# A layered kernel's GpSimd queue: shorter constant fills, earlier roots, splits and sums moved, four norms in halves

## The chip, the cores and the metric

The kernel runs on one core of a Trainium2 chip. The metric is the device time of one execution in microseconds; the number quoted is the median of three runs. Beside it stands one execution taken by the hardware profiler, and all rows of a trace come from that one. Engines are named as in the profile: PE is TensorE, DVE is VectorE, ACT is ScalarE, POOL is GpSimd and SP is SyncE, which issues the DMAs.

## What is computed

The reference is a small language-model tower over 2 sequences of 1024 tokens with 128 features:

```python
h = tok(x)                            # embedding, and a projected STFT of the one-hot tokens
h = h + attn0(layernorm(h))           # 8 heads of 64, causal, with its own residual
h = h + ffn0(layernorm(h))            # rfft, in-projection, router, 8 experts of 512, irfft, norm, residual
h = h + attn1(layernorm(h))           # softmax(x x^T) x, no weights
h = h + ffn1(layernorm(h))            # 8 experts, given indices and weights
```

`layernorm` subtracts the mean over the features and divides by the square root of the variance plus 1e-5. `ffn0` ends with a layer norm with gain and bias, and adds its own input. So a residual of that layer is the sum of `h`, of the normalised `h`, and of the bias `ln_b`.

## The kernel before, in words

Rows of tokens lie on 128 partitions, 16 tiles of 128 tokens, eight for each sequence (batch). Each engine has its own program, in an order written out by hand, and the engines meet at semaphores; nothing is planned at run time. The products that need full precision are made of three products of rounded parts: each operand is split into a high part and a low part (`product3`, L1254).

*Start (up to 66 us).* SP issues the loads in one queue: five for the token tables (`ids_loaded`), four more for the token stage (`tok_loaded`), then the attention's weights (`attn_loaded`, `w_head_loaded`), then 14 for the Fourier and expert stages (`fourier_loaded`, L464 to L470). VectorE compares frames with the vocabulary (L891), TensorE transforms them (L1241), projects them (L1245) and selects the rows for each token (L1250), ScalarE copies them into `h` (L755). GpSimd meanwhile writes constants: memsets (L566 to L590), and for each of three sets of head buffers four fills, made by the helper `fill` (L580) as an addition of two broadcast columns: rows 64 to 128 of `query_lm` and of `key_h1`, and then four rows at 64 and four at 96 of `key_h1`, which hold -1 so that a product subtracts the row maxima. It then splits the weights of the value projection (L616, L618) and of the first head (L611, L613), and takes the first two sets of inverse roots.

*A layer norm* is made by three helpers. `statistics` (L901) on VectorE: eight `bn_stats`, eight `bn_aggr`, one addition of epsilon for the variance of the eight tiles. `inverse_roots` (L602) on GpSimd: a power of -1/2 of 8 columns. `normalise` (L912) on VectorE: eight subtractions with multiplication. Norms have numbers: 0 and 1 are the two batches ahead of the first attention, 2 and 3 ahead of the Fourier layer, 4 and 6 the ones at its end, 5 and 7 ahead of the second attention, 8 ahead of the last layer. After the first norm, TensorE turns the tiles (`turn_rows`, L1260), ScalarE copies them rounded (`features_down`), VectorE takes the low parts (`low_features`, L918), and TensorE projects (`project`, L1289).

*Heads (66 to 296 us).* Eight heads for each of two batches, sixteen passes, each with TensorE, VectorE and ScalarE in a fixed interlacing. GpSimd masks, and splits the weights of the next head.

*Entry of the Fourier layer (296 to 386 us).* TensorE turns the heads' outputs and projects them, tile after tile (L1418, L1428); after each four tiles VectorE adds the residual (L1071). Then for each batch in turn: statistics, root, normalise, and `fold` (L1026), a tree of sums over the eight tiles, after which TensorE transforms (`transform`, L1435), the copies of the spectrum follow (`spectrum`, L428), and the input projection (L1451) in three parts with high (ScalarE, L820) and low parts (VectorE, `low_in`, L1043). GpSimd, at that time: splits w1 of the first two experts (L652, L654), takes roots 2 and 3, fills pads, splits w2 of the first two experts (`split_w2`, L656), sums the residual `base` of all 16 tiles in two additions (L719, L721), and, once the router's gap is there, takes a power for the gates (L723). In the code that order is

```python
            inverse_roots(2, 0)
            inverse_roots(3, 1)
            fill(h_hi[:, NF:FT * P], slice(0, P), zero, FT * P - NF).then_inc(pad_cleared, 1)
...
            for n in range(2):
                split_w2(n)
            pool.wait_ge(ln_ready, 2 * NT)
            pool.wait_ge(fourier_loaded, FOURIER_LOADS * 16)
            pool.tensor_tensor(base[:], h[:], ln[:], ALU.add).then_inc(base_f_ready, 1)
```

*Expert layer (386 to 453 us).* For each of eight experts, TensorE projects up and down in three column parts (`expert_steps`), ScalarE applies GELU, VectorE takes low parts (L1066) and scales the output (L1091). GpSimd's `split_and_add` (L683) splits w1 of the expert after the next, adds the scaled output's first part (L677), splits w2 of the next expert, and adds the other two parts. The result is transformed back, normalised, and the residual `base` is added (`add_back`, L1184), from which norms 5 and 7 start the second attention.

## Time and profile before

| what | us |
|---|---|
| median of 3 runs | 637.44 (636.62 to 637.56) |
| the profiled execution's own time | 636.17 |
| span in its trace | 634.5 |
| TensorE busy in the span | 556.7 |
| VectorE busy | 405.5 |
| ScalarE busy | 322.2 |
| GpSimd busy | 227.9 |

The span runs from the first instruction to the end of the last. A busy TensorE is one with a matmul in flight, not one at its peak. GpSimd is the least busy of the four over the whole span, but it is nearly always busy in the first tenth of it, and again around the middle. The granted clock of TensorE is given in shares of full speed: 1.00 is 2.4 GHz and 0.50 is 1.2 GHz; a number between them is a stretch with both.

### The profile page before, as it was taken

Reading aid. Unit: us, or ns where it says so; the run is one execution under the profiler, and the core shown is the slowest. Engines: PE = TensorE matmul, PEld = TensorE weight load, DVE = VectorE, ACT = ScalarE, POOL = GpSimd, SP = SyncE. Lnnn points to the kernel's source line nnn. Section 1 sums busy time; section 2 is a strip of 40 time slices with the busy share of each in tenths; the row PEclk is TensorE's granted clock in tenths of the full one; section 3 lists DMA queues with packets and bytes.
Section 4 is the critical chain, followed back from the end, with each engine's and each line's share of the span. In section 5 each row is a group of like instructions: output and inputs, shape, how many; then the busy total and the mean of one; then the engine's idle time right before and its main releaser. Section 6 shows DMA issues by size and latency. Waiting matters only on the chain.

```text
span 634.5 us, 12624 instructions
## 1 busy us (share of the span) xinstructions
PE 556.7 (88%) x4907; PEld 470.1 (74%) x4907; DVE 405.5 (64%) x1104; ACT 322.2 (51%) x626; POOL 227.9 (36%) x302
## 2 busy tenths in 40 slices
PE   3457799999999999988955799999928999999996
PEld 1446588877888888768935788999925899788885
DVE  2445767777777777641588668777589533666564
ACT  3135545455444454442422477888205443877873
POOL 9972121221212121113164218566512110357562
PEclk9859899999999999999986899999977999999999
DMA  5215644555544445600000133224000000442411
GB/s 157 93 34 136 139 105 102 126 127 129 128 107 106 101 100 114 156 1 2 2 2 0 41 94 130 86 76 145 11 0 1 1 1 17 121 130 67 119 48 33
DMA packets 29359, 48.97 MB, mean 77 GB/s; under 512 B 5201, under 2 KB 18457, under 8 KB 29250
## 3 DMA queue, kind: packets, MB, share of 16 engines
q1 hardware_dynamic: 29300, 48.17, 29.5%
q8 instruction: 39, 0.64, 0.4%
q14 instruction: 20, 0.16, 0.1%
HBM read 21.87 MB, written 1.12 MB: 36 GB/s over the span
## 4 chain that ended last, share of the span: by engine, by line
PE 72%; DVE 13%; POOL 8%; issue 4%; ACT 3%; POOLq 0%; DVEq 0%; ACTq 0%
PE bank L1352 12%; PE bank L1256 11%; PE bank L1258 10%; PE bank L1257 10%; PE bank L1311 7%; PE bank L1337 6%; PE bank L1338 5%; PE bank L1604 4%; POOL arena_r L580 4%; DVE ln L915 2%; PE bank L1428 1%; POOL rstd L606 1%; DVE stats L904 1%; POOL arena L677 1%; PE bank L1321 1%
## 5 line engine op out<-in xcount | busy, mean ns | idle before, releaser
L1066 DVE TENSOR_TENSOR arena_r<-bank,arena_r 128x342 fp32r<-128x342 f32 (+1 forms) x160 | 93.1, 585 | 57.0 <-ACT arena_r L838 54.9
L955 DVE CUSTOM_DVE_ANT_0 arena<-bank,arena 128x128 f32<-128x128 f32 (+3 forms) x128 | 62.9, 491 | 33.4 <-PE bank L1311 20.0
L1311 PE MATMUL bank<-arena_r 128*128 128x512 f32 (+1 forms) x192 | 76.7, 400 | 2.3 <-DVE max_part L957 1.3
L790 ACT ACTIVATE arena<-bank 128x512 f32<-128x512 f32 (+3 forms) x120 | 55.1, 470 | 44.8 <-PE bank L1338 43.3
L838 ACT CAST arena_r<-bank 128x342 fp32r<-128x342 f32 (+1 forms) x136 | 69.7, 512 | 4.3
L1337 PE MATMUL bank<-arena_r 128*128 128x512 f32 x192 | 69.5, 362 | 2.5 <-ACT arena L790 1.6
L1338 PE MATMUL bank<-arena_r 128*128 128x512 f32 x192 | 66.7, 347 | 0.0
L634 POOL TENSOR_SCALAR_AFFINE_SELECT arena<-arena 128x128 f32<-128x128 f32 x88 | 25.9, 295 | 109.2 <-ACT arena L790 106.1
L834 ACT ACTIVATE bank<-bank,b 128x342 f32<-128x342 f32 x96 | 50.5, 526 | 17.9 <-PE bank L1258 17.9
L957 DVE TENSOR_REDUCE max_part<-bank 128x1 f32<-128x512 f32 x64 | 44.1, 689 | 20.5 <-PE bank L1311 20.0
L1256 PE MATMUL bank<-arena_r,qk_lo 128*128 128x342 f32 (+1 forms) x160 | 56.2, 351 | 0.0
L1258 PE MATMUL bank<-arena_r,qk_lo 128*128 128x342 f32 (+1 forms) x160 | 56.0, 350 | 0.0
L1257 PE MATMUL bank<-arena_r 128*128 128x342 f32 (+1 forms) x160 | 55.6, 348 | 0.0
L1311 PEld LDWEIGHTS bank<-arena_r 128*128 128x128 f32 x192 | 36.1, 188 | 19.8 <-DVE max_cols L955 6.8
L677 POOL TENSOR_TENSOR arena<-arena 128x342 f32<-128x342 f32 (+1 forms) x35 | 36.6, 1045 | 37.5 <-DVE arena L1091 37.4
L1352 PE MATMUL bank<-arena 128*64 128x66 f32 x1344 | 48.7, 224 | 1.2 <-POOL h L634 1.2
L1352 PEld LDWEIGHTS bank<-arena 128*64 128x64 f32 x1344 | 43.3, 138 | 7.2 <-issue 4.7
L834 ACT ACTIVATE bank<-bank 128x512 f32<-128x512 f32 x64 | 37.8, 591 | 20.4 <-PE bank L1258 20.4
L1337 PEld LDWEIGHTS bank<-arena_r 128*128 128x128 f32 x192 | 36.3, 189 | 10.5 <-ACT arena L790 3.4
L606 POOL TENSOR_TENSOR rstd<-var_eps,minus_half 128x8 f32<-128x8 f32 x9 | 14.8, 1651 | 73.6 <-DVE var_eps L910 73.6
L776 ACT ACTIVATE arena<-bank,b_heads 128x512 fp32r<-128x512 f32 x32 | 22.1, 690 | 36.9 <-PE bank L1258 35.3
L1256 PE MATMUL bank<-arena_r,w_hi 128*128 128x342 f32 x96 | 32.8, 341 | 7.5 <-DVE arena_r L1048 6.4
(208 smaller groups left out, 1308.9 us busy)
## 6 DMA issues: line engine op xcount, KB each, us to landing
arena_r<-arena SPq DMA_DIRECT2D x80, 256.0 KB, 4.6
arena<-gates_f SPq DMA_DIRECT2D x8, 576.0 KB, 4.4
arena_r<-qk_lo SPq DMA_DIRECT2D x16, 256.0 KB, 5.4
w<-in_w_f SPq DMA_DIRECT2D x16, 256.0 KB, 4.0
w<-in_w_g SPq DMA_DIRECT2D x16, 256.0 KB, 4.8
arena<-gates_g SPq DMA_DIRECT2D x8, 512.0 KB, 4.4
inverse<-in_inverse SPq DMA_DIRECT2D x1, 896.0 KB
fwd_pair<-in_fwd_pair SPq DMA_DIRECT2D x1, 768.0 KB
```

The costliest lines, as they stand in the source:

```text
L790: act.activation(probs(n, c), st[c % 2][:, before:before + width], ACT.Exp, scale=DK ** -0.5).then_inc(probs_ready, 1)
L834: act.activation(values, values, ACT.Gelu, **bias).then_inc(hidden_ready[layer], 1)
L838: act.copy(hid_hi[layer][:, c, first:first + n], values).then_inc(hid_hi_ready[layer], 1)
L955: dve.tensor_tensor_reduce(masked_rows[:, 0:width], sm[m % 2][:, 0:width], mask_w[:, HALF - width:], 1.0, -3.0e38, ALU.add, ALU.max, to).t ...
L1066: dve.tensor_tensor(hid_lo[layer][:, c, first:first + n], values, high, ALU.subtract).then_inc(hid_lo_ready[layer], 1)
L1256: pe.matmul(to, left[0], right[1], start=start, stop=False)
L1257: pe.matmul(to, left[1], right[0], start=False, stop=False)
L1258: return pe.matmul(to, left[0], right[0], start=False, stop=stop)
L1311: pe.matmul(sm[m % 2][:, 0:cols], query_hh[b][:, P * j:P * (j + 1)], key_hl[b][:, HALF * c:HALF * c + cols], start=True, stop=True).then_i ...
L1337: pe.matmul(to, key_h1[b][:, keys], query_lm[b][:, queries], start=True, stop=False)
L1338: pe.matmul(to, key_hl[b][:, keys], query_hh[b][:, queries], start=False, stop=True).then_inc(scores_done, 1)
L1352: mm = pe.matmul(pv[half][rows:rows + DK, VW * (j % QT):VW * (j % QT + 1)], probs(n, c, at + rows, DK), v_all[:, b * TB + i, hd // 2, VW * ...
```

## The change

1. SP: the first three loads get a semaphore of their own, `seen_loaded`, and VectorE's first comparison waits for these alone. Ahead of the 14 Fourier loads SP waits for the four token loads.
2. GpSimd's fills: rows 64 to 128 of `key_h1` are filled from a column that holds -1 in its eight rows and 0 elsewhere, so a set has two fills. The third set is filled behind the weight splits.
3. VectorE, start: the low parts of batch 0 come ahead of the normalisation of batch 1.
4. GpSimd, entry of the Fourier layer: the two w2 splits come ahead of roots 2 and 3, behind a wait for the last scores of the heads; the residual sums leave this place and come as four pairs, of four tiles each, at the end of `split_and_add` for experts 1 to 4 of the first expert layer. The power for the gates comes ahead of two waits.
5. Norms 2, 3, 5 and 7 are made in halves of four tiles: statistics, variance, root and normalisation for each. At the entry of the Fourier layer VectorE's order is written out anew, with the halves between the four residual additions.

```diff
 C8 = float(np.sqrt(0.5))
-POOL_CONSTS = 15
+POOL_CONSTS = 17
+SET_CONSTS = 11
+HALVED = (2, 3, 5, 7)
 FAST = 256
...
+        def norms_before(n):
+            return n + sum(m < n for m in HALVED)
+        def norm_parts(n):
+            return (range(0, QT), range(QT, TB)) if n in HALVED else (range(TB),)
         def part_order(layer, e):
...
         def _(sp):
-            sp.dma_start(frames_i, a["ids_frames"]).then_inc(ids_loaded, 16)
-            sp.dma_start(vocab_row[:], a["vocab_row"]).then_inc(ids_loaded, 16)
-            sp.dma_start(dft64, a["dft64"]).then_inc(ids_loaded, 16)
+            sp.dma_start(frames_i, a["ids_frames"]).then_inc(seen_loaded, 16)
+            sp.dma_start(vocab_row[:], a["vocab_row"]).then_inc(seen_loaded, 16)
+            sp.dma_start(dft64, a["dft64"]).then_inc(seen_loaded, 16)
             sp.dma_start(ids_i, a["ids_bcast"]).then_inc(ids_loaded, 16)
...
             sp.dma_start(b_heads[:], a["b_qk"]).then_inc(attn_loaded, 16)
+            sp.wait_ge(tok_loaded, 4 * 16)
             for to, name in ((fwd_single[:], "fwd_single"), (fwd_pair[:], "fwd_pair"), (inverse[:], "inverse"),
...
             pool.wait_ge(pool_const, 1)
-            pool.memset(minus_one[:], -1.0).then_inc(pool_const, 1)
+            pool.memset(max_rows_col[:], 0.0).then_inc(pool_const, 1)
+            pool.wait_ge(pool_const, 2)
+            for at in MAX_AT:
+                pool.memset(max_rows_col[at:at + QT, :], -1.0).then_inc(pool_const, 1)
+            pool.wait_ge(pool_const, 4)
             for i in range(2):
...
                     pool.memset(v_all[:, b * TB:(b + 1) * TB, :, first:first + 2], 1.0).then_inc(pool_const, 1)
-            for i in range(SETS):
-                pool.wait_ge(pool_const, 2 * i + 9)
+            def fill_set(i):
+                pool.wait_ge(pool_const, SET_CONSTS + 2 * i)
                 fill(query_lm[i], slice(DK, P), zero, L).then_inc(pool_const, 1)
-                fill(key_h1[i], slice(DK, P), zero, L).then_inc(pool_const, 1)
-                pool.wait_ge(pool_const, 2 * i + 11)
-                for at in MAX_AT:
-                    fill(key_h1[i], slice(at, at + QT), minus_one, L).then_inc(ones_ready, 1)
-                pool.wait_ge(ones_ready, 2 * i + 2)
-            pool.wait_ge(pool_const, POOL_CONSTS)
+                fill(key_h1[i], slice(DK, P), max_rows_col, L).then_inc(pool_const, 1)
+            fill_set(0)
+            fill_set(1)
+            pool.wait_ge(pool_const, SET_CONSTS + 4)
...
-                pool.wait_ge(var_ready, n + 1)
-                tiles = slice(b * TB, (b + 1) * TB)
-                pool.tensor_tensor(rstd[:, tiles], var_eps[:, tiles], minus_half[:, tiles], ALU.pow).then_inc(rstd_ready, 1)
+                for i, part in enumerate(norm_parts(n)):
+                    pool.wait_ge(var_ready, norms_before(n) + i + 1)
+                    tiles = slice(b * TB + part.start, b * TB + part.stop)
+                    pool.tensor_tensor(rstd[:, tiles], var_eps[:, tiles], minus_half[:, tiles], ALU.pow).then_inc(rstd_ready, 1)
...
             split_head()
+            pool.wait_ge(w_head_split, 2)
+            fill_set(2)
+            pool.wait_ge(pool_const, POOL_CONSTS)
             inverse_roots(0, 0)
...
                     pool.tensor_copy(to, out_g[n % 2][:, 0:width]).then_inc(acc_added[layer], 1)
+            def residual_base(i):
+                tiles = slice(QT * i, QT * (i + 1))
+                pool.tensor_tensor(base[:, tiles], h[:, tiles], ln[:, tiles], ALU.add).then_inc(base_f_ready, 1)
+                pool.wait_ge(base_f_ready, 2 * i + 1)
+                pool.tensor_tensor(base[:, tiles], base[:, tiles], ln_b[:].unsqueeze(1).broadcast_to([P, QT, D]), ALU.add).then_inc(base_f_ready, 1)
...
                         add_out(layer, e * K + k)
+                if layer == 0 and 1 <= e <= NT // QT:
+                    residual_base(e - 1)
...
-            inverse_roots(2, 0)
-            inverse_roots(3, 1)
+            pool.wait_ge(scores_done, HEADS * NS)
+            for n in range(2):
+                split_w2(n)
             fill(h_hi[:, NF:FT * P], slice(0, P), zero, FT * P - NF).then_inc(pad_cleared, 1)
...
             pool.wait_ge(pad_cleared, 4)
-            for n in range(2):
-                split_w2(n)
+            inverse_roots(2, 0)
+            inverse_roots(3, 1)
+            pool.wait_ge(gap_ready, 1)
+            pool.tensor_tensor(odds[:], euler[:], gap[:], ALU.pow).then_inc(odds_ready, 1)
             pool.wait_ge(ln_ready, 2 * NT)
             pool.wait_ge(fourier_loaded, FOURIER_LOADS * 16)
-            pool.tensor_tensor(base[:], h[:], ln[:], ALU.add).then_inc(base_f_ready, 1)
-            pool.wait_ge(base_f_ready, 1)
-            pool.tensor_tensor(base[:], base[:], ln_b[:].unsqueeze(1).broadcast_to([P, NT, D]), ALU.add).then_inc(base_f_ready, 1)
-            pool.wait_ge(gap_ready, 1)
-            pool.tensor_tensor(odds[:], euler[:], gap[:], ALU.pow).then_inc(odds_ready, 1)
...
         def _(dve):
-            dve.wait_ge(ids_loaded, 5 * 16)
+            dve.wait_ge(seen_loaded, 3 * 16)
             dve.tensor_tensor(seen, frames_i.unsqueeze(1).broadcast_to([N_FFT, VOCAB, NFR]), vocab_row[:].unsqueeze(2).broadcast_to([N_FFT, VOCAB, NFR]), ALU.is_equal).then_inc(seen_ready, 1)
+            dve.wait_ge(ids_loaded, 2 * 16)
             dve.wait_ge(tok_cleared, 3)
...
+            def tile_statistics(n, b, part, rows=h):
+                for i in part:
+                    dve.bn_stats(stats[:, b * TB + i, :], rows[:, b * TB + i, :]).then_inc(stats_done, 1)
+                for i in part:
+                    dve.wait_ge(stats_done, TB * n + i + 1)
+                    dve.bn_aggr(mv[:, b * TB + i, :], stats[:, b * TB + i, :]).then_inc(mean_done, 1)
+                dve.wait_ge(mean_done, TB * n + part.stop)
+                tiles = slice(b * TB + part.start, b * TB + part.stop)
+                dve.tensor_scalar(var_eps[:, tiles], mv[:, tiles, 1], LN_EPS, None, ALU.add).then_inc(var_ready, 1)
             def statistics(n, b, rows=h):
-                for t in range(b * TB, (b + 1) * TB):
-                    dve.bn_stats(stats[:, t, :], rows[:, t, :]).then_inc(stats_done, 1)
-                for i, t in enumerate(range(b * TB, (b + 1) * TB)):
-                    dve.wait_ge(stats_done, TB * n + i + 1)
-                    dve.bn_aggr(mv[:, t, :], stats[:, t, :]).then_inc(mean_done, 1)
-                dve.wait_ge(mean_done, TB * (n + 1))
-                tiles = slice(b * TB, (b + 1) * TB)
-                dve.tensor_scalar(var_eps[:, tiles], mv[:, tiles, 1], LN_EPS, None, ALU.add).then_inc(var_ready, 1)
+                for part in norm_parts(n):
+                    tile_statistics(n, b, part, rows)
+            def normalise_part(n, b, i):
+                dve.wait_ge(rstd_ready, norms_before(n) + i + 1)
+                for k in norm_parts(n)[i]:
+                    t = b * TB + k
+                    dve.tensor_scalar(ln[:, t, :], h[:, t, :], mv[:, t, 0:1], rstd[:, t:t + 1], ALU.subtract, ALU.mult).then_inc(ln_ready, 1)
             def normalise(n, b):
-                dve.wait_ge(rstd_ready, n + 1)
-                for t in range(b * TB, (b + 1) * TB):
-                    dve.tensor_scalar(ln[:, t, :], h[:, t, :], mv[:, t, 0:1], rstd[:, t:t + 1], ALU.subtract, ALU.mult).then_inc(ln_ready, 1)
+                for i in range(len(norm_parts(n))):
+                    normalise_part(n, b, i)
...
             normalise(0, 0)
+            low_features(0, 0)
             normalise(1, 1)
-            low_features(0, 0)
...
-            for b in range(B):
-                for i in range(2 * b, 2 * b + 2):
-                    dve.wait_ge(out_done, 4 * i + 4)
-                    dve.tensor_tensor(h[:, 4 * i:4 * i + 4, :], bank[4 + i].rearrange("p (t d) -> p t d", d=D), base[:, 4 * i:4 * i + 4, :], ALU.add).then_inc(h_ready, 1)
-                dve.wait_ge(h_ready, 6 + 2 * b)
-                statistics(2 + b, b)
-                normalise(2 + b, b)
-                if b == 1:
-                    low_in(0)
-                fold(b)
+            def residual(i):
+                dve.wait_ge(out_done, 4 * i + 4)
+                dve.tensor_tensor(h[:, 4 * i:4 * i + 4, :], bank[4 + i].rearrange("p (t d) -> p t d", d=D), base[:, 4 * i:4 * i + 4, :], ALU.add).then_inc(h_ready, 1)
+                dve.wait_ge(h_ready, 5 + i)
+            first, second = norm_parts(2)
+            residual(0)
+            tile_statistics(2, 0, first)
+            normalise_part(2, 0, 0)
+            residual(1)
+            tile_statistics(2, 0, second)
+            normalise_part(2, 0, 1)
+            residual(2)
+            tile_statistics(3, 1, first)
+            fold(0)
+            residual(3)
+            normalise_part(3, 1, 0)
+            tile_statistics(3, 1, second)
+            normalise_part(3, 1, 1)
+            low_in(0)
+            fold(1)
             hidden_low(0, 0, 0)
...
                     dve.scalar_tensor_tensor(out=ot[:, t, :], in0=ot[:, t, :], scalar=mv[:, t, 0:1], in1=ln_g[:], op0=ALU.subtract, op1=ALU.mult).then_inc(ot_scaled, 1)
-                dve.wait_ge(rstd_ready, n + 1)
-                dve.wait_ge(base_f_ready, 2)
+                dve.wait_ge(rstd_ready, norms_before(n) + 1)
+                dve.wait_ge(base_f_ready, 2 * NT // QT)
                 for t in tiles:
```

## Rows read from the trace of the kernel before

**Rows 1.** The page's chain that ended last, by engine and line.

```profile
PE bank L1352 12%; PE bank L1256 11%; PE bank L1258 10%; PE bank L1257 10%; PE bank L1311 7%; PE bank L1337 6%; PE bank L1338 5%; PE bank L1604 4%; POOL arena_r L580 4%; DVE ln L915 2%; PE bank L1428 1%; POOL rstd L606 1%; DVE stats L904 1%; POOL arena L677 1%; PE bank L1321 1%
```

**Rows 2.** Timeline of GpSimd, first 40 us: start, duration, line, op, tiles.

```profile
6.37 4.91 POOL L580 TENSOR_TENSOR arena_r<-zero 64x1024 fp32r<-64x1024 f32 x2
11.36 4.22 POOL L580 TENSOR_TENSOR arena_r<-minus_one,zero 4x1024 fp32r<-4x1024 f32 x2
15.65 3.75 POOL L580 TENSOR_TENSOR arena_r<-zero 64x1024 fp32r<-64x1024 f32 x2
...
31.15 0.61 POOL L616 CAST w_hi<-arena 128x512 fp32r<-128x512 f32 x1
...
33.95 3.27 POOL L606 TENSOR_TENSOR rstd<-var_eps,minus_half 128x8 f32<-128x8 f32 x2
```

**Rows 3.** Timeline of VectorE, first 41 us and the attention's output.

```profile
21.69 1.64 DVE L904 BATCH_NORM_STATS2 stats<-h 128x6 f32<-128x128 f32 x8 [4.47 <-ACT h L755]
...
23.91 1.42 DVE L910 TENSOR_SCALAR var_eps<-mv 128x8 f32<-128x8 f32 x1
...
35.64 4.19 DVE L915 TENSOR_SCALAR ln<-h,mv,rstd 128x128 f32<-128x128 f32 x16 [6.49 <-POOL rstd L606]
...
302.53 0.69 DVE L1071 TENSOR_TENSOR h<-bank,base 128x512 f32<-128x512 f32 x1 [5.29 <-PE bank L1428]
```

**Rows 4.** Timeline of TensorE, first 41 us.

```profile
14.66 2.26 PE L1245 MATMUL bank<-arena 33*34 33x39 f32 x32 [4.08 <-DMA arena<-in_upsample]
...
40.58 0.77 PE L1256 MATMUL bank<-ln_lo,w_head_hi 128*128 128x512 f32 x1 [2.27 <-DVE ln_lo L924]
```

**Rows 5.** Chain in order of time, 296 to 350 us: start, duration, what.

```profile
307.78 0.70 DVE h L1071
...
314.85 0.69 DVE arena L1030
...
318.67 1.21 DVE h L1071 x2
...
324.05 6.06 DVE ln L915 x8
330.12 0.66 DVE arena_r L1048
330.77 4.51 DVE arena L1030
...
342.88 0.77 PE bank L1438 x2
...
349.46 0.70 PE bank L1451 x2
```

**Rows 6.** Timeline of GpSimd, entry of the Fourier layer.

```profile
330.19 4.55 POOL L719 TENSOR_TENSOR base<-h,ln 128x2048 f32<-128x2048 f32 x1 [0.16 <-DVE ln L915]
```

**Rows 7.** DMA issues, first 60 us: transfer, count, KB, us to landing.

```profile
b_heads<-in_b_qk SPq DMA_DIRECT2D x1, 4.0 KB, 6.9
```

**Rows 8.** Timeline of SP, first 75 us and the end of the heads.

```profile
10.58 0.43 SPq L463 DMA_DIRECT2D b_heads<-in_b_qk  x1
...
262.15 0.43 SPq L500 DMA_DIRECT2D w<-in_w_f  x1
```

**Rows 9.** By stretch: span, PE, PEld, DVE, ACT, POOL, granted clock, DMA, GB/s.

```profile
92.35:106.50 14.15, 14.15 (x191) 11.45 (x193) 10.60 (x30) 7.00 (x15) 2.38 (x9) 1.00 0.49 113
...
343.00:350.00 7.00, 6.48 (x18) 5.06 (x19) 3.67 (x11) 0.00 (x0) 0.00 (x0) 0.60 0.00 0
```

**Rows 10.** Timeline of GpSimd inside the first expert layer.

```profile
401.30 0.93 POOL L677 TENSOR_TENSOR arena<-arena 128x342 f32<-128x342 f32 x1 [2.95 <-DVE arena L1091]
```

**Rows 11.** Timeline, third stage's norms of the first batch.

```profile
467.86 2.18 DVE L1188 SCALAR_TENSOR_TENSOR arena<-arena,mv,ln_g 128x128 f32<-128x128 f32 x8
468.03 1.68 POOL L606 TENSOR_TENSOR rstd<-var_eps,minus_half 128x8 f32<-128x8 f32 x1 [9.16 <-DVE var_eps L910]
...
476.32 2.14 DVE L915 TENSOR_SCALAR ln<-h,mv,rstd 128x128 f32<-128x128 f32 x8 [1.75 <-POOL rstd L606]
```

4 lines of the change are left out of this document (2 added, 2 removed).

## The prediction, made before the changed kernel ran

> **What bounds the kernel now.** I read the page's chain of waits first, because it says which engine's work the end hangs on. Most of it is TensorE, but one GpSimd line, the fills of L580, holds a share that no matmul shares with it [rows 1]. So I went to the two places where the chain leaves TensorE: the first 41 us, and the stretch from the attention's output to the expert layer.
>
> In the first 41 us, GpSimd's timeline shows three sets of fills, one after the other. Each set has two fills of 64 rows and two of 4 rows, and the 4-row pair costs about as much as the 64-row pair (4.22 against 4.91; 3.75 in a later set) [rows 2]. Only at 31.15 come the weight splits, at 33.95 the two roots. VectorE began its first statistics at 21.69 and has both batches' variances long before, but starts to normalise at 35.64 [rows 3]. TensorE's first projection waits for that until 40.58 [rows 4].
>
> In the second stretch, the chain by time goes through VectorE. Eight normalisations take 6.06 us, where sixteen took 4.19 at the start [rows 3]; the first fold, 0.69 in the first batch, takes 4.51 in the second, and the next one does alike [rows 5]. GpSimd's residual sum of 128x2048 starts at 330.19 and takes 4.55 [rows 6], a second one follows: each fold ends just after one of them. Two engines' SBUF-to-SBUF work runs in turn here, not side by side.
>
> **The change part by part.**
>
> *Start, GpSimd.* The six 4-row fills go, two per set; three memsets of one column come, for which I allow 0.3. Fills begin at 6.7; two sets (4.91 + 3.75) end at 15.4; the splits take 33.95 - 31.15 = 2.8 [rows 2], to 18.2. They wait for the attention loads: the last takes 6.9 to land [rows 7] from its issue at 10.58 [rows 8], so 17.5. I expect it earlier, as the Fourier loads now stand behind a wait; at worst the splits end at 20.3. The third set (3.75) ends at 22.0, at worst 24.05.
>
> *Start, loads.* The first comparison on VectorE waits for three loads, not five, and SP holds 14 Fourier loads until the token loads have landed. Today TensorE idles 4.08 us for the upsampling table until 14.66 [rows 4]; the Fourier loads are issued from 11.0 on and share its engines. The gain lies between 0 and 4.1; I take 1.3, since they can slow only the last third of that table's way, nearer the low end. Behind SP's new wait stand tables that TensorE first reads after 318.67 [rows 5] and the head moves, which need the first projection: nobody waits.
>
> *Start, VectorE.* Statistics begin at 21.69 - 1.3 = 20.4. One batch takes 2.2 (21.69 to 23.91), and 0.2 for the variance, which took 1.42 beside a fill [rows 3]. GpSimd gets the first variance at 22.8, and its root (1.65) ends at 24.5; VectorE ends the second batch at 25.2 and normalises then, not at 35.64: 10.4. The low halves of the first batch now stand ahead of the second batch's normalisation. Before, 4.94 us lay between the start of normalising and the first projection [rows 3, 4]; of it 4.19 for sixteen tiles and 0.75 behind them; now it is 2.1 for eight tiles and an estimated 1.0 (those 0.75 and a short wait for the first half's copy): 3.1. That gives 1.8. What is moved behind is the second batch's normalisation (2.1); its reader is TensorE after eight value projections, so that cover holds; the first low halves of the queries wait for it on VectorE, and still come 1.7 earlier than now. First projection at 28.3: **12.3 us**. Bounds: 11.0 with loads as now, 13.8 where the table lands at once and GpSimd's fills bound.
>
> *Entry of the expert layer.* The splits of w2 go to GpSimd's idle time after the last scores; their loads were issued by 262.15 [rows 8], some 30 us before. SP's next w2 load waits for these splits and only moves ahead. With splits and sums gone, nothing of GpSimd's stands beside VectorE's second batch but roots. In the new order: second quarter's residual at 307.78, four statistics (1.3), root, four normalisations, done near 312. VectorE then waits for the third quarter's output at 313.1 (the quarters come 5.3 apart: 302.53 [rows 3], 307.78 [rows 5]), takes residual and half statistics to 315.2, and only then folds batch 0 (314.85 before): 0.35 late, and TensorE's first transform with it. The fold takes 318.67 - 314.85 = 3.8 [rows 5], to 319.0. Residual, four normalisations, statistics, root and four more end by 325; the low part of the first input projection (0.66 in the row at 330.12 [rows 5], which waits for the projection, 0.35 later than before and by my estimate near 325.7) ends at 326.4. TensorE's first up projections start there, 4.5 earlier. Fold 1 ends at 326.4 + 3.8 = 330.2, and the second transform starts at 330.3 instead of 342.88: 12.6. From there to the next input projection (349.46) took 6.6, at a granted clock of 0.60 [rows 5, 9], between the levels of 1.2 GHz (0.50) and 2.4 GHz (1.00), because TensorE had idled. Without that idle time the products halve to 3.3, and VectorE's low halves and spectrum copies, now the later ones, make it 4.2: 2.4. Together **15.0 us**. If the clock is granted at 1.2 GHz all the same, 12 remain.
>
> *Residual sums.* Four pairs of 128x512 now follow experts 1 to 4. A pair is a quarter of two sums like that of 4.55 [rows 6]: 2.3 us. In an expert's 11.3 us GpSimd waits 2.95 ahead of one addition [rows 10], so the pair fits, moves the next splits by under 2 us, and its cost is nothing. If that cover were gone, 4 x 2.3 = 9.2.
>
> *Halved norms of the third stage.* VectorE idles 1.75 for the root at 476.32 [rows 11]. A root of 4 columns costs between 0.83 and 1.65; I take 1.2, and it runs beside the other half's work. Left are some 0.3 of waiting and 0.25 for extra instructions: **1.2 us** (0.4 to 1.5). For the second batch nobody waits.
>
> *A rule against it.* Halving puts roots beside VectorE's folds and normalisations. A root of 1.68 ran beside eight two-input instructions of VectorE, and these took 2.18 together, 0.27 each [rows 11], no more than the normalisations at the start: roots cost VectorE nothing. The Trainium skill, page "SBUF — State Buffer", section "Who interferes with whom", states that a VectorE instruction with two SBUF inputs and a GpSimd instruction that reads SBUF exclude each other for the whole instruction. The folds bear that out, the root's rows do not; by the rule the sum below would be 3 us smaller. I go by the root's own rows.
>
> **The sum.** 12.3 + 15.0 + 1.2 = 28.5. Against the profiled execution's span of 634.5 that is 606.0. Its own time was 636.17, 1.27 under the median of the three runs, so the median stands 2.94 over the span: 608.9, say 609.
>
> **The rivals.**
>
> *The clock stays low at the entry.* For it: gaps remain between TensorE's pieces there. Against: the longest comes to some 1.6 us by the times above, where TensorE stood idle through all of the slow normalisation. Then 3 us are lost: 612.
>
> *The start gains less.* Loads land as now, GpSimd ends late: 11.0, and 610.5; if fills beside VectorE's work run slow too, 612.
>
> *The root excludes VectorE's folds and normalisations,* about twice 1.65 on the path: 612. The page above states it; the rows speak against it.
>
> *GpSimd becomes the bound of the expert layer.* Each pair lands ahead of the next expert's split, addition and second split. It decides once more than the idle time per expert is used: at most 9.2, so 618. Against: 2.95 of idle time ahead of one addition alone.
>
> *Slower than before.* One lever is big enough: TensorE's clock in the 16 heads. They would have to enter with another rhythm, with gaps that cost the grant. A head takes 14.15 us, all of it TensorE [rows 9], so half the clock costs up to 14 us each; from three heads on (42 against 28.5) the kernel is slower, about 651. Against: inside the loop nothing is changed.
>
> **How the numbers follow.** Forecast 0.62, its own range 606 to 612; low clock 0.12; weak start 0.10; exclusion 0.06; GpSimd bound 0.05; slower 0.02; the remaining 0.03 is more gain than summed (a warmer clock at the first projection). The range from 605 to 615 takes in all but GpSimd's bound, the slower case and the tails, some 0.15. About 0.2% is what a measurement of this kernel can tell from no change. Faster by more than that 0.97; within it 0.01, where costs happen to cancel the gain; slower 0.02.
>
> **What would show it.** In the changed profile: L580's share of the chain gone; first normalisation near 25 and first projection near 28; folds of batch 1 at 0.7 each; second transform some 25 us earlier than now in absolute time; GpSimd's waits ahead of L677 shorter for four experts with TensorE unbroken there. Wrong would be: normalisation waiting for GpSimd's third set, a fold longer than 1.5 us, TensorE waiting for w2, or head periods other than now.

## The result and the profile after

The changed kernel takes **609.04 us** (median of 4 runs, 608.0 to 610.35), the kernel before beside it 637.03 (636.55 to 637.56, 4 runs): a ratio of 0.9564, 95% interval 0.9548 to 0.9581. The profiled execution took 608.0, its span is 606.3. Forecast were 609 and a span of 606.0. One of run 3's six executions further down took 644.34 at a granted clock of 0.83, where the others had 0.97 to 0.98, so its median is that of the other five.

Where the time went is read best from one table: the moments at which TensorE begins a stage, from the timelines of the profiled executions (us). "Heads end" is the first turn of the heads' outputs behind the last weighing, "T1" and "T2" the transforms of the two batches, "in 2" the second batch's input projection, "back" the inverse transform at the end of the expert layer, "third" the first product of the third stage, which begins with the second attention.

| kernel | first projection | heads end | T1 | T2 | in 2 | back | third | span |
|---|---|---|---|---|---|---|---|---|
| before | 40.58 | 295.94 | 318.82 | 342.88 | 349.46 | 456.91 | 480.39 | 634.5 |
| after | 28.75 | 283.89 | 307.00 | 318.12 | 322.29 | 429.91 | 451.97 | 606.3 |

Differences of one column between the rows give what had been gained by then: 11.83, 12.05, 11.82, 24.76, 27.17, 27.00, 28.42, and 28.2 at the end. So the start gave 12.05, the entry of the Fourier layer 27.17 - 12.05 = 15.12, the third stage 28.42 - 27.00 = 1.42, and the rest took back 0.4.

**The start.** The chain in order of time, first 45 us (start, duration, what), where before it ran through the fills [rows 1]:

```profile
4.89 9.00 DMA arena<-in_upsample
...
14.02 2.27 PE bank L1295 x32
...
25.86 2.04 DVE ln L948 x8
...
34.22 6.71 DMA arena_r<-qk_lo
...
41.07 0.35 PE bank L1361
```

No fill is in it. It now goes through the transfer of the upsampling table (9.00 us), the 32 small products of L1295, which I call the encoder, VectorE, and, ahead of the first score rows, the key rows' transfer. GpSimd's timeline of the same stretch, to hold against [rows 2]:

```profile
11.94 1.89 POOL L591 TENSOR_TENSOR arena_r<-zero 64x1024 fp32r<-64x1024 f32 x1
...
16.87 0.61 POOL L631 CAST w_hi<-arena 128x512 fp32r<-128x512 f32 x1 [1.19 <-DMA b_heads<-in_b_qk]
...
21.64 1.89 POOL L591 TENSOR_TENSOR arena_r<-max_rows_col,zero 64x1024 fp32r<-64x1024 f32 x1
23.71 1.65 POOL L621 TENSOR_TENSOR rstd<-var_eps,minus_half 128x8 f32<-128x8 f32 x1 [0.17 <-DVE var_eps L936]
```

The first root starts at 23.71, 10.2 us earlier, and waits 0.17: the third set of fills ends at 23.53, the variance comes at 23.57. Both are on time for each other, so neither could have come much earlier alone. VectorE and TensorE, to hold against [rows 3, 4]:

```profile
25.77 2.13 DVE L948 TENSOR_SCALAR ln<-h,mv,rstd 128x128 f32<-128x128 f32 x8
27.91 0.69 DVE L962 TENSOR_TENSOR ln_lo<-bank,ln_hi 128x512 fp32r<-128x512 f32 x1
```

```profile
14.02 2.26 PE L1295 MATMUL bank<-arena 33*34 33x39 f32 x32 [5.27 <-DMA arena<-in_upsample]
...
28.75 0.77 PE L1306 MATMUL bank<-ln_lo,w_head_hi 128*128 128x512 f32 x1 [0.35 <-DVE ln_lo L962]
```

**The entry of the Fourier layer.** VectorE's timeline: the first two folds of batch 0, the last normalisations, the first fold of batch 1, which had taken 4.51 [rows 5]:

```profile
303.04 0.69 DVE L1068 TENSOR_TENSOR arena<-ln 128x512 f32<-128x512 f32 x1
303.64 0.68 DVE L1069 TENSOR_TENSOR arena<-ln 128x512 f32<-128x512 f32 x1
...
310.99 1.12 DVE L948 TENSOR_SCALAR ln<-h,mv,rstd 128x128 f32<-128x128 f32 x4 [1.12 <-POOL rstd L621]
...
314.15 0.68 DVE L1068 TENSOR_TENSOR arena<-ln 128x512 f32<-128x512 f32 x1
```

GpSimd's timeline: a root beside these two folds, one with nothing beside it, a residual pair, the wait ahead of an addition in an expert that has a pair behind it and in one that has none (2.95 before [rows 10]), a root of the third stage:

```profile
303.21 1.38 POOL L621 TENSOR_TENSOR rstd<-var_eps,minus_half 128x4 f32<-128x4 f32 x1 [4.31 <-DVE var_eps L936]
309.95 1.01 POOL L621 TENSOR_TENSOR rstd<-var_eps,minus_half 128x4 f32<-128x4 f32 x1 [5.36 <-DVE var_eps L936]
...
363.46 1.28 POOL L704 TENSOR_TENSOR base<-h,ln 128x512 f32<-128x512 f32 x1
364.82 1.29 POOL L706 TENSOR_TENSOR base<-base,ln_b 128x512 f32<-128x512 f32 x1
...
374.28 0.93 POOL L695 TENSOR_TENSOR arena<-arena 128x342 f32<-128x342 f32 x1 [1.77 <-DVE arena L1141]
...
419.56 0.92 POOL L695 TENSOR_TENSOR arena<-arena 128x342 f32<-128x342 f32 x1 [2.92 <-DVE arena L1141]
...
446.60 1.01 POOL L621 TENSOR_TENSOR rstd<-var_eps,minus_half 128x4 f32<-128x4 f32 x1 [3.90 <-DVE var_eps L936]
```

The table of windows (start:end, length, busy times of PE, PEld, DVE, ACT, POOL, then the granted clock, DMA share, GB/s) shows the granted clock at 1.00, which is 2.4 GHz, through the entry, where it was 0.60 ahead of the second input projection [rows 9], and TensorE without a gap for 55.7 us of the expert layer:

```profile
307.00:314.40 7.40, 5.28 (x21) 3.35 (x21) 4.83 (x20) 2.31 (x7) 1.01 (x1) 1.00 0.00 1
314.40:318.30 3.90, 3.90 (x29) 3.90 (x30) 3.83 (x13) 3.05 (x6) 0.00 (x0) 1.00 0.02 4
318.30:322.30 4.00, 3.10 (x17) 2.44 (x16) 3.51 (x11) 1.36 (x4) 0.00 (x0) 1.00 0.00 0
...
369.30:425.00 55.70, 55.70 (x356) 55.56 (x355) 42.26 (x88) 43.79 (x98) 41.87 (x41) 1.00 0.28 92
```

### The profile page after: what moved, and what is told of

Its sections match the earlier page's. It is cut to its first block, busy times and chain, and to the rows that moved or that the text cites. A ratio compares the mean times of both kernels' runs of the same rounds, so it can differ in the third digit from the quotient of the medians.

```text
span 606.3 us, 12637 instructions
## 1 busy us (share of the span) xinstructions
PE 553.3 (91%) x4907; PEld 466.6 (77%) x4907; DVE 390.9 (64%) x1108; ACT 321.9 (53%) x626; POOL 218.8 (36%) x308
## 3 DMA queue, kind: packets, MB, share of 16 engines
HBM read 21.87 MB, written 1.12 MB: 38 GB/s over the span
## 4 chain that ended last, share of the span: by engine, by line
PE 74%; DVE 10%; ACT 5%; issue 4%; DMA 3%; POOL 3%; SPq 0%; POOLq 0%; DVEq 0%; ACTq 0%
PE bank L1402 12%; PE bank L1306 10%; PE bank L1308 10%; PE bank L1307 10%; PE bank L1361 8%; PE bank L1387 6%; PE bank L1388 5%; PE bank L1654 4%; PE bank L1478 2%; DMA arena<-in_upsample 1%; ACT arena_r L863 1%; ACT bank L859 1%; DVE stats L930 1%; DMA arena_r<-qk_lo 1%; POOL arena L695 1%
## 5 line engine op out<-in xcount | busy, mean ns | idle before, releaser
L1307 PE MATMUL bank<-arena_r 128*128 128x342 f32 (+1 forms) x160 | 55.7, 348 | 0.0
L1361 PEld LDWEIGHTS bank<-arena_r 128*128 128x128 f32 x192 | 36.4, 190 | 20.2 <-DVE max_cols L993 6.8
L1387 PEld LDWEIGHTS bank<-arena_r 128*128 128x128 f32 x192 | 36.4, 190 | 9.9 <-ACT arena L815 2.7
L621 POOL TENSOR_TENSOR rstd<-var_eps,minus_half 128x4 f32<-128x4 f32 (+1 forms) x13 | 16.9, 1299 | 66.6 <-DVE var_eps L936 66.6
L1388 PEld LDWEIGHTS bank<-arena_r 128*128 128x128 f32 x192 | 36.4, 190 | 4.0
```

Of the source, the lines that this page charges most:

```text
L1307: pe.matmul(to, left[1], right[0], start=False, stop=False)
L1361: pe.matmul(sm[m % 2][:, 0:cols], query_hh[b][:, P * j:P * (j + 1)], key_hl[b][:, HALF * c:HALF * c + cols], start=True, stop=True).then_i ...
L1387: pe.matmul(to, key_h1[b][:, keys], query_lm[b][:, queries], start=True, stop=False)
L1388: pe.matmul(to, key_hl[b][:, keys], query_hh[b][:, queries], start=False, stop=True).then_inc(scores_done, 1)
```

## The experiments

Each kernel is the changed one with the edit shown. Times are medians, ratios go to the kernel before, which ran beside each group. The changed kernel's own median was 609.04 (ratio 0.9564), and 608.82 when run again (0.9575). Stage starts of the profiled executions, read as in the table above:

| run | first projection | heads end | T1 | T2 | in 2 | back | third | span | median |
|---|---|---|---|---|---|---|---|---|---|
| old fills | 38.97 | 293.49 | 316.60 | 327.72 | 331.90 | 439.52 | 461.59 | 615.0 | 616.82 |
| third set first | 29.36 | 283.91 | 307.03 | 318.14 | 322.32 | 431.44 | 453.50 | 607.8 | 609.42 |
| loads not held | 29.01 | 283.57 | 306.69 | 317.81 | 321.99 | 429.63 | 451.70 | 606.0 | 608.2 |
| low halves after | 31.48 | 286.87 | 309.99 | 321.10 | 325.28 | 433.88 | 455.94 | 609.6 | 610.64 |
| sums back | 29.07 | 284.63 | 307.74 | 325.60 | 332.21 | 439.68 | 461.73 | 616.0 | 616.83 |
| splits back | 29.54 | 285.50 | 308.62 | 323.79 | 330.56 | 438.16 | 460.21 | 614.5 | 613.69 |
| whole norms | 28.57 | 283.05 | 306.06 | 319.56 | 323.37 | 431.95 | 455.41 | 609.7 | 611.52 |
| sums twice | 29.05 | 283.48 | 306.59 | 317.70 | 321.88 | 434.96 | 457.01 | 611.3 | 613.58 |
| encoder first | 28.56 | 284.06 | 307.18 | 318.30 | 322.48 | 430.80 | 452.86 | 606.8 | 608.46 |
| roots first | 25.96 | 282.09 | 305.20 | 316.32 | 320.50 | 428.45 | 450.51 | 604.8 | 606.65 |
| changed again | 28.60 | 282.94 | 306.06 | 317.17 | 321.35 | 428.95 | 451.01 | 604.5 | 608.82 |
| third set last | 26.38 | 281.50 | 304.61 | 315.73 | 319.91 | 427.56 | 449.63 | 603.1 | 605.77 |

Executions of one kernel differ by up to 4.9 us (whole norms: 610.17 to 615.1; changed again: 606.19 to 609.88). So under 1 us a median decides little, and what counts is the length of the stage that was edited. A profile is one of these executions, so its span can differ from the median by as much.

**1. The old fills, and all three sets ahead of the splits.**

```diff
-                fill(key_h1[i], slice(DK, P), max_rows_col, L).then_inc(pool_const, 1)
+                fill(key_h1[i], slice(DK, P), zero, L).then_inc(pool_const, 1)
+                for at in MAX_AT:
+                    fill(key_h1[i], slice(at, at + QT), max_rows_col, L).then_inc(ones_ready, 1)
...
+            fill_set(2)
             pool.wait_ge(pool_const, POOL_CONSTS)
```

> The changed kernel with GpSimd's old start alone: four fills a set (two of 64 rows, two of 4 rows) and all three sets ahead of the weight splits and the first roots; the order on VectorE, the held Fourier loads, the expert layer and the norms stay as changed. Theory: the 4-row fills and the third set held the first roots, so GpSimd ends its fills near 31 and the first normalisation goes back from 25.8 to about 35.5 us; the first projection from 28.75 to about 38.6; the kernel loses 9.5 to 10.5 us (near 619 where the changed kernel had 609.0). Rival (the start gained through the loads and VectorE's order): the loss is under 4 us.

Measured: 616.82, ratio 0.9682 (0.9656 to 0.9707). The first projection is 10.22 later, the heads' end 9.60, the median 7.8, under the range expected. From the start of the third stage to the end this profile has 153.4, the changed kernel's 154.3, and the changed kernel run again 153.5; so 0.9 of the shortfall is scatter in a stretch that was not edited. GpSimd's and TensorE's timelines of this run:

```profile
27.43 3.85 POOL L592 TENSOR_TENSOR arena_r<-max_rows_col,zero 4x1024 fp32r<-4x1024 f32 x2
...
34.14 3.27 POOL L627 TENSOR_TENSOR rstd<-var_eps,minus_half 128x8 f32<-128x8 f32 x2
```

```profile
36.23 2.27 PE L1322 MATMUL bank<-ident,ln 128*128 128x128 f32 x8 [12.53 <-DVE ln L951]
...
38.97 0.77 PE L1309 MATMUL bank<-ln_lo,w_head_hi 128*128 128x512 f32 x1 [0.47 <-DVE ln_lo L965]
```

Two fills of 4 rows take 3.85, as long as two of 64 rows (3.74). The roots stand behind all twelve fills and the splits, and VectorE waits for them; so the rival (under 4) falls.

**2. The third set ahead of the splits.**

```diff
             fill_set(1)
-            pool.wait_ge(pool_const, SET_CONSTS + 4)
+            fill_set(2)
+            pool.wait_ge(pool_const, POOL_CONSTS)
```

> The changed kernel with the short fills, but the third set back ahead of the weight splits. Theory: the splits stood waiting for the attention loads (1.19 us on GpSimd), so the place of the third set is worth next to nothing: GpSimd is through with both near 22.5 to 23.5 either way, the first variance comes at 23.6, and the time moves by under 0.3 us. Rival (only the later third set lets the roots come at once): first normalisation 2 to 4 us later, the same on the time.

Measured: 609.42, ratio 0.9547 (0.9522 to 0.9573), the heads' end at 283.91 against 283.89. The splits started at 19.56 without a wait, and the first root at 23.60 waited for its variance. The set's new place brought nothing. Runs 1 and 2 have the same place for it and differ by the fills alone, so the fewer fills are what counts.

**3. The Fourier loads not held.**

```diff
-            sp.wait_ge(tok_loaded, 4 * 16)
```

> The changed kernel with the 14 Fourier loads issued at once, as before the change, not held until the token loads have landed. The prediction put a gain of 1.3 us (0 to 4.1) on the earlier upsampling table. The changed kernel's trace shows the encoder's matmuls at 14.02 where they stood at 14.66, so the theory now is: they go back to about 14.6 and the kernel loses about 0.6 us; and the attention loads (the last one) land later, by up to 2 us, which GpSimd's splits wait for, still ahead of the first variance. Rival (the table's landing is its own affair, other loads do not touch it): 14.0 stays and the time moves by under 0.2.

Measured: 608.2, ratio 0.9555 (0.9527 to 0.9583). The encoder's matmuls start at 14.18, inside the 13.83 to 14.54 of the nine profiles that hold the loads and keep the encoder's wait, and the table's transfer took 9.16 us from its issue, where with the loads held it took 9.00 in the changed kernel and 9.52 in run 6. The rival holds: no effect of the loads on the table can be told from the scatter. The 0.64 between 14.66 [rows 4] and 14.02 is about as much as such executions differ anyway (0.71).

**4. The low halves behind the second normalisation.**

```diff
-            low_features(0, 0)
             normalise(1, 1)
+            low_features(0, 0)
```

> The changed kernel with VectorE's old order at the start: the second batch's eight normalisations ahead of the first batch's low halves. The prediction put 1.8 us on this order. Theory: the first projection goes from 28.75 to about 30.7, by 1.9; but the first score rows wait for key rows that a DMA carries, and those for low halves that stand behind both pieces of VectorE's work in either order, so only about 1.3 us reach the end. Rival: all of it is hidden behind that DMA, 0.

Measured: 610.64, ratio 0.9586 (0.9564 to 0.9608): 1.6 to 1.8 over the changed kernel's two medians. In the profile the first projection is 2.73 later, of which 0.21 is a later encoder and 0.5 a wait of VectorE for the token products, so about 2.0 are the order's. Most of it reaches the end. The intervals overlap, but each of the five times (610.45 and more) lies above all ten of the changed kernel (610.35 and less); so the rival falls, and the key rows' transfer hides less than expected.

**5. The residual sums back at the entry.**

```diff
-                if layer == 0 and 1 <= e <= NT // QT:
-                    residual_base(e - 1)
...
             pool.wait_ge(fourier_loaded, FOURIER_LOADS * 16)
+            pool.tensor_tensor(base[:], h[:], ln[:], ALU.add).then_inc(base_f_ready, 1)
+            pool.wait_ge(base_f_ready, 1)
+            pool.tensor_tensor(base[:], base[:], ln_b[:].unsqueeze(1).broadcast_to([P, NT, D]), ALU.add).then_inc(base_f_ready, 1)
```

> The changed kernel with the two residual sums of 128x2048 back at the entry of the expert layer, right behind the roots, in place of the four pairs of 128x512 after experts 1 to 4; the w2 splits stay early and the norms stay in halves. Theory (SBUF-to-SBUF work of GpSimd and VectorE runs in turn): the sums start near 312, each of the two folds of the second batch (0.68 now) ends just after one of them, near 316.7 and 321.4; the second transform goes from 318.1 to about 324; TensorE has idled by then and is granted 1.2 GHz for it, some 2.4 more: 8.4 us lost in all (6 if the clock holds), near 617. Rival (the sums only held up GpSimd's own next work): folds stay at 0.7 and the loss is under 1 us.

Measured: 616.83, ratio 0.9686 (0.9662 to 0.9709), 7.8 over. GpSimd's, then VectorE's timeline of this run, and the windows ahead of T2 and from T2 to the second input projection:

```profile
312.92 4.55 POOL L745 TENSOR_TENSOR base<-h,ln 128x2048 f32<-128x2048 f32 x1 [1.23 <-DVE ln L949]
317.54 4.83 POOL L747 TENSOR_TENSOR base<-base,ln_b 128x2048 f32<-128x2048 f32 x1
```

```profile
314.88 3.13 DVE L1069 TENSOR_TENSOR arena<-ln 128x512 f32<-128x512 f32 x1
317.94 4.98 DVE L1070 TENSOR_TENSOR arena<-ln 128x512 f32<-128x512 f32 x1
```

```profile
318.30:322.30 4.00, 0.65 (x6) 0.56 (x6) 4.00 (x1) 2.07 (x5) 4.00 (x1) 0.85 0.00 0
325.60:332.20 6.60, 6.10 (x16) 4.69 (x16) 3.79 (x11) 0.00 (x0) 0.00 (x0) 0.56 0.00 0
```

The sums end at 317.47 and 322.37, the folds at 318.01 and 322.92, 0.55 behind each. From T1 to T2 are 17.86 where the changed kernel has 11.12, from T2 to the second input projection 6.61 where it has 4.17: 6.7 by the folds, and 2.4 by TensorE's clock, which is 0.56 after its idle time. Both terms of the theory are there.

**6. The w2 splits back behind the last roots.**

```diff
-            for n in range(2):
-                split_w2(n)
...
             inverse_roots(3, 1)
+            for n in range(2):
+                split_w2(n)
```

> The changed kernel with the four splits of w2 (4.7 us in all) back behind the last roots of the entry, in place of GpSimd's idle time after the last scores; the residual sums stay in the expert layer. Theory: they run from 311 to 315.7, beside the last four normalisations (1.12 now) and the first fold, which they stretch: the fold of the second batch ends 1 to 2 us later and the kernel loses that. Rival one (no contention by splits): under 0.3. Rival two (the splits cost what normalisations of 6.06 against 2.13 for eight suggest): 3 to 4 us.

Measured: 613.69, ratio 0.9629 (0.9599 to 0.9658): 4.7 over, more than the theory and than either rival. The four executions lie far apart, from 611.42 at a mean granted clock of 0.972 to 616.22 at 0.963, and the profile is of the last. GpSimd's first and last split, VectorE's four normalisations, TensorE behind them, and the window:

```profile
312.53 1.04 POOL L681 TENSOR_TENSOR qk_lo<-w,zero 128x512 fp32r<-128x512 f32 x1
...
315.99 1.26 POOL L683 TENSOR_TENSOR arena_r<-w,qk_lo 128x512 fp32r<-128x512 f32 x1
```

```profile
312.60 4.73 DVE L948 TENSOR_SCALAR ln<-h,mv,rstd 128x128 f32<-128x128 f32 x4 [1.12 <-POOL rstd L621]
```

```profile
318.14 0.39 PE L1306 MATMUL bank<-arena_r,w_hi 128*128 128x342 f32 x1 [3.80 <-DVE arena_r L1086]
```

```profile
318.30:322.30 4.00, 4.00 (x22) 4.00 (x21) 3.93 (x14) 3.29 (x6) 0.00 (x0) 0.66 0.01 4
```

Four normalisations that take 1.12 take 4.73: they begin beside the first split and end at 317.33, just behind the last (317.25). The theory let them and the folds share the splits' time; in fact each of the four waited for a whole split. TensorE idles 3.80 for that, where it idled 1.66 in the changed kernel, and the clock behind it is 0.66 in the window, where it was 1.00. T1 to T2 is 4.05 longer: 2.14 by the gap, and 1.91 because TensorE takes 5.65 for the products behind it, which took 3.74. T2 to the second input projection is 2.60 longer. So most of what this profile loses is the clock's, and as the times show, not every execution loses that much.

**7. All norms whole.**

```diff
-HALVED = (2, 3, 5, 7)
+HALVED = ()
...
+            for b in range(B):
+                residual(2 * b)
+                residual(2 * b + 1)
+                statistics(2 + b, b)
+                normalise(2 + b, b)
+                if b == 1:
+                    low_in(0)
+                fold(b)
```

> The changed kernel with all four norms whole again and VectorE's old order at the entry; GpSimd's moved splits and sums stay as changed, and so does the start. Theory: at the entry the halves are worth little, as the first fold then comes about 1 us earlier and the second within 0.5 of now; in the third stage 1.4 is lost again, as the root of eight columns (1.65) stands alone ahead of the normalisations: 1.4 to 2 us in all, near 610.7. Rival (the halves are what freed the entry): 5 us or more.

Measured: 611.52, ratio 0.9614 (0.9587 to 0.964): 2.5 over. From "back" to "third" are 23.46, where the changed kernel has 22.06: the third stage's 1.4. At the entry, T1 to T2 is 2.38 longer and the next step 0.36 shorter, so the halves are worth about 2 there, not nothing, and not the 5 of the rival. TensorE's timeline and the window:

```profile
314.36 0.40 PE L1298 MATMUL bank<-arena_r,w_hi 128*128 128x342 f32 x1 [2.58 <-DVE arena_r L1086]
```

```profile
314.40:318.30 3.90, 3.90 (x17) 3.90 (x17) 3.83 (x13) 2.82 (x5) 0.00 (x0) 0.56 0.02 4
```

The first fold of batch 1 came at the same absolute time (314.13 against 314.15), but T1 had come 0.94 earlier. Counted from T1 it is 0.92 later, and TensorE's gap grew by as much, from 1.66 to 2.58; the clock behind it is 0.56, and the products that took 3.74 take 5.20.

**8. Each residual pair twice.**

```diff
                     residual_base(e - 1)
+                    residual_base(e - 1, 4 * e - 2)
```

> The changed kernel with each of the four residual pairs done twice (the second writes the same values again), so GpSimd has another 2.6 us after each of experts 1 to 4. It tests the rival by which GpSimd becomes the bound of the expert layer: GpSimd waited 1.3 to 1.8 us ahead of an addition in those experts and 2.9 in the others, so one more pair is over the idle time by about 1 us an expert. Theory: GpSimd falls behind by about 1 us per expert, some 4 us after four experts, and the next w1 and w2 splits come late for TensorE by what the double buffers do not cover: a loss of 0 to 4 us, likeliest 2; in the later experts GpSimd catches up. If instead the whole 10.4 us show, GpSimd was the bound all along; if nothing shows, the buffers cover it.

Measured: 613.58, ratio 0.9639 (0.9611 to 0.9667), 4.5 over, just past the range expected. TensorE's waits from 322 to 436 us in this run (what waited, for what: total, times, longest) have a line that the changed kernel lacks:

```profile
PE bank L1311 <- POOL arena_r L683: 3.0, 3, 1.0
```

Behind the first doubled pair GpSimd has no wait left, and TensorE waits 1.0 for the second part of w2 in three experts. From the second input projection to the inverse transform are 113.08 us, 5.5 more than in the changed kernel. Of these, 1.5 are lost ahead of the first pair (to 340 us the granted clock is 0.82, in the changed kernel 0.91), 3.0 are these waits, and the last 1.0 is not traced. So the pairs cost some 4, the upper end of the range expected, and GpSimd would bound this layer with two pairs an expert, and does not with one.

**9 to 11. The table's own semaphore, the first roots ahead of the third set, and the changed kernel again.** Run 9 lets the encoder start without the upsampling table, which it does not read; run 10 adds the second edit.

```diff
-            sp.dma_start(tok_sel[0:NFR, :], a["upsample"]).then_inc(tok_loaded, 16)
+            sp.dma_start(tok_sel[0:NFR, :], a["upsample"]).then_inc(up_loaded, 16)
...
-            pe.wait_ge(tok_loaded, 4 * 16)
+            pe.wait_ge(tok_loaded, 3 * 16)
...
             pe.wait_ge(tab_ready, 1)
+            pe.wait_ge(up_loaded, 16)
```

```diff
-            fill_set(2)
-            pool.wait_ge(pool_const, POOL_CONSTS)
             inverse_roots(0, 0)
             inverse_roots(1, 1)
+            pool.wait_ge(rstd_ready, 2)
+            fill_set(2)
+            pool.wait_ge(pool_const, POOL_CONSTS)
```

> The changed kernel with a semaphore of its own for the upsampling table, so that the encoder's 32 small matmuls, which do not read that table, wait only for the spectrum and the encoder's weights; the token products wait for the table. Expected: the encoder starts near 11.3 instead of 14.0, the token products near 14.2 instead of 16.6, the first variance comes 2.4 us earlier. Theory (GpSimd's third set of fills, which ends at 23.5, now stands ahead of the first roots): the roots can come only 0.2 earlier, and the time moves by at most 0.4. Rival (GpSimd is no longer what the start waits for): the whole 2.4 us show, near 606.6.

> The same as the run before it, and the third set of fills moved behind the two first roots on GpSimd. Theory: now the first root starts near 21.2, the first normalisation near 23.4 instead of 25.8, the first projection near 26.4 instead of 28.75, and the kernel gains 2.2 to 2.4 us on the changed one, near 606.7. Rival (the first scores wait for the key rows' transfer or for GpSimd's later fills instead): under 0.5.

> The changed kernel once more, unedited, as the measure for the two runs beside it: 609.0 us, 0.956 of the time before, within 0.2%.

Measured beside each other: 608.46 (ratio 0.956, 0.9542 to 0.9579), 606.65 (0.9546, 0.9523 to 0.9569), 608.82 (0.9575, 0.9556 to 0.9594). In run 9 the encoder starts at 11.11, and the first projection is where it was (28.56 against 28.60): GpSimd's third set ends at 23.65 and the root follows at 23.73. In run 10 the projection comes at 25.96, 2.6 earlier; the medians of runs 10 and 11 differ by 2.2, though their intervals overlap. So behind the fills the table stood as the start's next bound, and behind the table the fills again. Run 10 has a new wait, as the third set now runs beside VectorE's second normalisation. GpSimd's second fill of the set, and these normalisations:

```profile
26.83 1.89 POOL L593 TENSOR_TENSOR arena_r<-max_rows_col,zero 64x1024 fp32r<-64x1024 f32 x1
```

```profile
26.76 3.84 DVE L951 TENSOR_SCALAR ln<-h,mv,rstd 128x128 f32<-128x128 f32 x8
```

**12. The third set behind the start's big sums,** on top of run 10. Waits for the third set move to the third head.

```diff
-            fill_set(2)
-            pool.wait_ge(pool_const, POOL_CONSTS)
             pool.wait_ge(ln_ready, NT)
...
+            pool.wait_ge(base_ready, 2)
+            fill_set(2)
+            pool.wait_ge(pool_const, POOL_CONSTS)
...
-            dve.wait_ge(pool_const, POOL_CONSTS)
+            dve.wait_ge(pool_const, SET_CONSTS + 4)
...
+                if n == SETS - 1:
+                    dve.wait_ge(pool_const, POOL_CONSTS)
```

> The run with the roots first, and the third set of fills moved on, behind GpSimd's two big sums of the start; the first heads wait for two sets only, VectorE and TensorE wait for the third ahead of the third head. In the run with the roots first the eight normalisations of the second batch took 3.84 us beside the third set, where they take 2.13 undisturbed. Theory (those fills and VectorE's normalisations run in turn): they fall back to 2.13, the low halves of the first queries, 30.52 there, come near 28.9, and up to 1.6 us of it show, near 605.3. Rival (the first score rows wait for the key rows' transfers, not for these halves; or the sums now stretch VectorE's work): within 0.3 of 606.65.

Measured: 605.77, ratio 0.9511 (0.9491 to 0.953), the fastest version here; its interval does not touch that of the changed kernel run again. VectorE's and TensorE's timelines:

```profile
27.18 2.13 DVE L952 TENSOR_SCALAR ln<-h,mv,rstd 128x128 f32<-128x128 f32 x8
```

```profile
38.85 0.36 PE L1368 MATMUL bank<-arena_r 128*128 128x256 f32 x1 [0.37 <-DMA arena_r<-qk_lo]
```

The normalisations are back at 2.13, the low halves of the queries come 1.3 earlier (29.22 against 30.52), and 0.6 of it shows at the heads' end, as the score rows wait for the key rows' transfer. So theory and rival had a part of it each.

## The prediction, point by point

**The number.** The median of 609.04 for a forecast of 609 is closer than the kernel's own scatter (606.19 to 610.35 in ten executions) lets anyone foretell, and so in part luck: the start came 0.25 short, the entry and the third stage gave 0.34 more, and the rest took back 0.4.

**Start, 12.3.** Measured 11.83 at the first projection, 12.05 at the heads' end. The first normalisation came at 25.77 (forecast 25.2), which is 9.9 of the 10.4 forecast. Run 1 gives 9.6 of the start to the shorter fills and the order of GpSimd's queue, run 2 next to nothing of that to the third set's place, run 4 about 2 to the low halves (forecast 1.8). The step that missed is the table's: 1.3 were put on loads that share its engines. The encoder moved by 0.64, and run 3 shows that holding the loads is worth nothing that can be told from the scatter; without those 0.64 the start stands near 11.2, by the prediction's own bound of 11.0 for loads as before. VectorE's first comparison does start earlier, at 4.15 instead of 5.97, but the table hides that in the changed kernel. What the encoder waited for was a transfer of 9 us that it has no use for (run 9). GpSimd's splits ended near 19.7, not 18.2, as they waited until 16.87 for the last attention load; the worst case of 20.3 had held that.

**Entry, 15.0.** Measured 15.12. From the heads' end to T1 the time is 0.23 longer (0.35 forecast), T2 comes 12.71 earlier on that count (12.6), and the step to the second input projection takes 4.17 instead of 6.58, which is 2.41 (2.4). Runs 5 and 6 show the cause: sums hold folds, splits hold normalisations, an idle TensorE loses its clock. Put back one at a time, the sums lengthen the entry of the profile by 9.2, the splits by 6.7, the whole norms by 2.0, in all 17.9, more than the 15.1 gained: a fall of the clock stands in each of the three. So the term of 2.4 for the clock had the right size, and it rests on all three moves together.

**Residual sums, nothing.** From the second input projection to the inverse transform are 107.62 us, before 107.45. The pair was mis-sized, as it takes 2.57, not 2.3, but its cover held. GpSimd's wait ahead of an addition fell to 1.77 from 2.95 [rows 10], and run 8 shows the limit one pair further on.

**Third stage, 1.2.** Measured 1.42, and 1.40 in run 7. The root of four columns, taken at 1.2, takes 1.01.

**The rule.** The prediction went by the root's rows, and the total bears that out: the first fold, which began before its root, took 0.69, and the second, which began while the root ran, 0.68, as without one. What it did not foresee is that the root pays, 1.38 in place of 1.01, on an engine with time to spare. In runs 5, 6 and 10 it is VectorE that pays, whole instructions at a time. The Trainium skill, page "SBUF — State Buffer", section "Who interferes with whom", says that VectorE instructions with two SBUF inputs contend with a GpSimd instruction that reads SBUF, and `tensor_scalar` in its two-port form with GpSimd, that the loser is blocked fully, and that the order of issue decides who it is; the traces agree for folds (4.98 for 0.69) and normalisations (4.73 for 1.12) beside sums and splits, and do not show it for a fold that begins beside a running root.

**The rivals.** The low clock did not come (1.00 in the entry's windows), though it came back in runs 5, 6 and 7 with any one of the three moves undone, behind TensorE gaps of 6.64, 3.80 and 2.58 us. The weak start (11.0) did not come, though only 0.2 parts it from the 11.2 named above. GpSimd did not bound the expert layer, with one pair an expert. From the first projection to the heads' end are 255.14, before 255.36, so the heads kept their rhythm.

## What to carry to other kernels

An engine that is idle most of the time can still hold the chain, by where in its queue a short, needed piece of work stands; move the bulk behind it, and away from the other engine that works SBUF to SBUF at that moment. Look also at what a wait is for: a semaphore that counts four loads makes its reader wait for the slowest of them, needed or not. And where TensorE waits, a longer wait can cost its clock as well: in run 7 a gap longer by 0.9 us cost 2.

## What the runs showed of the hardware

- A fill on GpSimd took as long on 4 partitions (3.85 for two) as on 64 (3.74): its price did not go by the number of partitions. A residual sum of 128x512 took 1.28 and one of 128x2048 4.55, so it goes by the elements of a partition.
- A transfer of 272 KB in 34 rows took 9.00 us to land (9.52 in run 6), and 9.16 with 14 further loads behind it (run 3). From 12 to 14 us, while SP holds those loads in the changed kernel, the 16 DMA engines are busy for a mean share of 0.13 (the row below). The Trainium skill, page "DMA: Bandwidth & Descriptors", section "Why a DMA increments its semaphore by 16 and not by 1", says that a transfer is spread over the largest number of engines up to 16 that divides its rows on both sides. An estimate by that page for 34 rows is two engines; two of 16 are 0.125, which the share of 0.13 fits. No run here tried another number of rows.

```profile
12.00:14.00 2.00, 0.00 (x0) 0.01 (x1) 0.00 (x0) 0.00 (x0) 2.00 (x2) 1.00 0.13 41
```

- TensorE's clock also falls in the first expert's products, in a stretch that differs between executions. The window 322.3 to 335 us of the changed kernel, then of run 2, which does the same work there:

```profile
322.30:335.00 12.70, 11.54 (x63) 10.69 (x64) 6.79 (x39) 7.21 (x16) 2.98 (x3) 0.87 0.10 31
```

```profile
322.30:335.00 12.70, 11.59 (x53) 10.79 (x54) 5.34 (x31) 5.67 (x13) 1.79 (x1) 0.73 0.10 31
```

With 0.73 in place of 0.87 the layer was 1.5 us longer in run 2. What makes it fall earlier or later there stays open.
